# Weight low parts on GpSimd, one joint top-2 search and earlier squares in a two-mixture transformer kernel

### What does this kernel compute?

```
x = x + conv0(ln_c(x))                  # linear attention over 256 positions of an image
t = to_tokens(x)
t = t + ffn0(ln_t(t))                   # 8 experts, top 2 of logits, GELU, no dropping
x = from_tokens(t)
x = x + conv1(ln_c(x))                  # squeeze 1x1, expand 1x1 and 3x3
t = to_tokens(x)
t = t + ffn1(ln_t(t))                   # 16 experts, top 2 with capacity 64, ReLU
return from_tokens(t)

# ffn0
logits = x @ gate_w.T
vals, idx = top_k(logits, 2); w = softmax(vals)
for e in range(8):                      # hidden size 512
    out += comb[:, e:e+1] * (gelu(x @ w1[e].T + b1[e]) @ w2[e].T + b2[e])
```

### What does the change do?

1. `masks0` works on both groups at once: each small operation of the top-2 search in the first mixture covers two groups. The gating order becomes: tokens of both groups, moments of both, values of both, one search, then the positions of both.
2. The 22 squares of the second mixture's first eleven experts, of which 8 stood behind the attention, 8 in the gating and 6 in the first mixture, and part of the first mixture's, move into stretches of the attention. `scales(1)` moves from chunk 18 to the start of the gating.
3. Five of the first mixture's experts are split in the attention (before: six) and three at the overflow branch (before: two).
4. Of the eleven experts split during the first mixture, two stay with VectorE (at the last image of group 0 and at chunk 3). For the other nine ScalarE makes the high part at chunks 5, 9, ..., 37, and GpSimd makes the low part in two operations of 128x1024: it multiplies the float32 weights by their scale in place, and subtracts the high part.
5. ScalarE copies both parts of the first dispatched image, and runs a one-element GELU behind the overflow branch.

```
-        SPLITS0 = {("chunk0", 20 + 3 * n): 1 for n in range(EARLY)}
+        SPLITS0 = {(FIRST_AFTER[IMG - 1], 0): 1, ("chunk0", 3): 1}
+        POOL_SPLITS = {("chunk0", 5 + 4 * n): 1 for n in range(EARLY - 2)}
+        Q_SQUARES, K_SQUARES, ROOT_SQUARES, HIGH_SQUARES, PROJ_SQUARES = 6, 14, 11, 3, 4
...
+            skipped = [e for e in range(E0 + 2, E0 + EARLY)]
             def low_weights(count):
                 for _ in range(count):
-                    e = lows[0]
+                    e = lows[0] if lows[0] < skipped[0] else lows[0] + len(skipped)
...
+            def first_of_both(vals, big, mask):
+                ids = c("expert")[:, 0:E0].unsqueeze(1).broadcast_to([P, G * TL, E0])
+                ties = rt[:, 0, TIES, :].rearrange("p (n e) -> p n e", e=E0)
+                link(v_.tensor_reduce(rs[:, :, big, :], vals, AX_X, ALU.max))
+                link(v_.tensor_tensor(both(TIES), vals, over_experts(rs[:, :, big, :]), ALU.is_equal))
+                link(v_.scalar_tensor_tensor(out=ties, in0=ties, scalar=-1000.0, in1=ids, op0=ALU.mult, op1=ALU.add))
+                link(v_.tensor_reduce(rs[:, :, 7, :], both(TIES), AX_X, ALU.min))
+                return v_.tensor_tensor(both_masks(mask).rearrange("p g (t e) -> p g t e", t=TL), both(TIES),
+                                        over_experts(rs[:, :, 7, :]), ALU.is_equal)
...
-            for n, (step, g) in enumerate(GATING0):
-                low_weights(SPLITS.get(GATING0[n - 1], 0) if n > 0 else 0)
-                if step == "moments":
-                    moments(0, g)
-                elif step == "masks":
-                    token_values(L0, 0, g)
-                    masks0(g)
-                    low_tokens(0, g)
-                elif step == "firsts":
-                    place(L0, 0, g)
-                    if g == 0:
-                        hot(L0, 0, 0, 0)
+            scales(1)
+            for g in range(G):
+                moments(0, g)
+            for g in range(G):
+                token_values(L0, 0, g)
+            masks0()
+            for g in range(G):
+                low_tokens(0, g)
+            for g in range(G):
+                place(L0, 0, g)
...
             overflows(act, overflow_gelu)
+            op(spare[:, 0:1], eps6[:], ACT.Gelu)
...
             overflows(pool, overflow_gather)
+            for e in range(E0 + 2, E0 + EARLY):
+                pool.wait_ge(w_low, 2 * e)
+                pool.wait_ge(w_high, 2 * e + 2)
+                at = BATCH[1][2] + e - BATCH[1][0]
+                scaled = WF[:, at, :].rearrange("p (a n) -> p a n", a=2)
+                nc.gpsimd.tensor_tensor(scaled, scaled, ws[:, e, :].unsqueeze(2).broadcast_to([P, 2, HID]), ALU.mult
+                                        ).then_inc(pool_scaled, 1)
+                pool.wait_ge(pool_scaled, e - E0 - 1)
+                nc.gpsimd.tensor_tensor(W16[:, at - 1, WB:2 * WB], WF[:, at, :], W16[:, at - 1, 0:WB], ALU.subtract
+                                        ).then_inc(w_low, 2)
             gather_all(L0, 0)
```

More of the change, by code:

```diff
@@ L67, in metaformer @@
     BATCH = ((0, E0, LATE + 1), (E0, EARLY, 1), (E0 + EARLY, E1 - EARLY, EARLY + 1))
-    LAG0, LAG1 = 1, 3
     LAG = (4, 3)
@@ L223, in metaformer @@
         consts_set = sm_("consts_set")
+        pool_scaled = sm_("pool_scaled")
         dve_chain = sm_("dve_chain")
@@ L254, in squeezed @@
                         s("bsq")[rows, :])
-        def skewed(names, lag):
-            return [(names[t - g * lag], g) for t in range(len(names) + lag) for g in range(G)
-                    if 0 <= t - g * lag < len(names)]
         IMAGES = [f"image{b}" for b in range(IMG)]
         FIRST_IMAGES = [f"first image{b}" for b in range(IMG)]
-        GATING0 = skewed(["tokens", "moments", "masks", "firsts"], LAG0)
         AFTER = [f"after image{b}" for b in range(IMG)]
@@ L288, in metaformer @@
             ORDER0 += [(FIRST_IMAGES[b], 0), (FIRST_AFTER[b], 0)]
-        first_others[18] = first_others.get(18, []) + [("sums", 1)]
         ORDER0 += with_ticks(0, first_others)
@@ L295, in metaformer @@
         ORDER1 = with_ticks(1, second_others)
-        FIRST_SPLITS, BRANCH_SPLITS = E0 - 2, 2
-        SPLITS = {}
-        SQUARES = {("attention", 0): 8, ("masks", 0): 4, ("masks", 1): 4}
-        SPLITS0 = {("chunk0", 20 + 3 * n): 1 for n in range(EARLY)}
-        SQUARES0 = {("first image3", 0): 2, ("chunk0", 2): 1, ("chunk0", 6): 1, ("chunk0", 10): 1, ("chunk0", 13): 1}
+        FIRST_SPLITS, BRANCH_SPLITS = E0 - 3, 3
+        SPLITS0 = {(FIRST_AFTER[IMG - 1], 0): 1, ("chunk0", 3): 1}
+        POOL_SPLITS = {("chunk0", 5 + 4 * n): 1 for n in range(EARLY - 2)}
+        Q_SQUARES, K_SQUARES, ROOT_SQUARES, HIGH_SQUARES, PROJ_SQUARES = 6, 14, 11, 3, 4
         SPLITS1 = {("chunk1", 10 + n): 1 for n in range(E1 - EARLY)}
         SQUARES1 = {("chunk1", n): 2 for n in range(E1 - EARLY)}
-        assert FIRST_SPLITS + BRANCH_SPLITS + sum(SPLITS.values()) + sum(SPLITS0.values()) + sum(SPLITS1.values()) == E0 + E1
-        assert sum(SQUARES.values()) + sum(SQUARES0.values()) == 2 * EARLY
+        assert FIRST_SPLITS + BRANCH_SPLITS + sum((SPLITS0 | POOL_SPLITS).values()) + sum(SPLITS1.values()) == E0 + E1
+        assert Q_SQUARES + K_SQUARES + ROOT_SQUARES + HIGH_SQUARES + PROJ_SQUARES == 2 * (E0 + EARLY)
         assert sum(SQUARES1.values()) == 2 * (E1 - EARLY)
@@ L404, in tokens @@
                 for h in range(NH):
+                    if i == 0 and g == 1 and h == 1:
+                        pe.wait_ge(scale_ready, 2)
                     for j in range(h * TL // NH, (h + 1) * TL // NH):
@@ L517, in firsts @@
                 pe.wait_ge(late_loaded, 32)
-                pe.wait_ge(masks_ready[g], i + 1)
+                if i == 0:
+                    pe.wait_ge(masks_ready[0], 1)
+                else:
+                    pe.wait_ge(masks_ready[g], 2 - g)
                 positions(g, L.E, 0, BANK).then_inc(pos1_done[g], 1)
@@ L640, in back @@
                         last.then_inc(back_done[g], 1)
-            for step, g in GATING0:
-                if step == "tokens":
-                    tokens(L0, 0, g)
-                elif step == "firsts":
-                    firsts(L0, 0, g)
-                    seconds(L0, 0, g)
+            for g in range(G):
+                if g == 1:
+                    weight_sums(1)
+                tokens(L0, 0, g)
+            for g in range(G):
+                firsts(L0, 0, g)
+                seconds(L0, 0, g)
             pe.wait_ge(over_found, 1)
@@ L720, in _ @@
                     chunk(L0, 0, g)
[L721 to L724, removed]
                 elif step in FIRST_IMAGES:
@@ L814, in _ @@
             act.wait_ge(bq_centred, 3)
+            squares(Q_SQUARES)
             for g in range(G):
@@ L820, in _ @@
                 op(SQ[:, g, :], Q2[:, g, :], ACT.Square).then_inc(q2_ready, 1)
-            squares(8)
+            squares(K_SQUARES - 6)
             for g in range(G):
@@ L829, in _ @@
                 op(qs[:, g, 2, :], U(g)[:, TL:2 * TL], ACT.Sqrt).then_inc(qroot, 1)
-            squares(2)
+            squares(ROOT_SQUARES)
             for g in range(G):
@@ L833, in _ @@
                 op(kn[:, g, 0, :], kn[:, g, 1, :], ACT.Sqrt).then_inc(kroot, 1)
-                high_weights((1, FIRST_SPLITS - 1)[g])
+                high_weights(1)
+            for n in range(FIRST_SPLITS - 2):
+                squares(1 if n < HIGH_SQUARES else 0)
+                high_weights(1)
             for g in range(G):
@@ L837, in _ @@
                 op(SQ[:, g, :], V(g), ACT.Identity, bias=s("bv")).then_inc(attn_ready, 1)
-            squares(SQUARES[("attention", 0)])
+            squares(PROJ_SQUARES)
             def high_tokens(i, g):
@@ L845, in slots @@
             def slots(L, i, g, b):
-                for a in range(1 + b % 2):
+                for a in range(2 if (i, g, b) == (0, 0, 0) else 1 + b % 2):
                     act.wait_ge(xg_done[g], 2 * IMG * i + 2 * b + a + 1)
@@ L849, in slots @@
                        ).then_inc((xgh_ready, xgl_ready)[a][g], 1)
[L851 to L855, removed]
-                elif step == "masks":
-                    high_tokens(0, g)
-                high_weights(SPLITS.get((step, g), 0))
-                squares(SQUARES.get((step, g), 0))
-            for g in range(G):
-                act.wait_ge(top_ready[g], 1)
+            for g in range(G):
+                token_squares(0, g)
+            for g in range(G):
+                std(1, g, 1e-5)
+            for g in range(G):
+                high_tokens(0, g)
+            act.wait_ge(top_ready[0], 1)
+            for g in range(G):
                 op(rs[:, g, 3, :], rs[:, g, 1, :], ACT.Exp).then_inc(exp_ready[g], 1)
@@ L921, in between @@
                 elif step == "masks":
-                    act.wait_ge(top_ready[g], 2)
+                    act.wait_ge(top_ready[g], 2 - g)
```

(32 more changed lines are left out.)

### What did one profiled run look like?

One profiled execution on the slowest core, in us unless ns is written; L12 is line 12 of the kernel. 1 busy time (PEld: TensorE's weight loads), 2 busy tenths in 40 slices (PEclk: granted clock), 3 DMA queues, 4 the chain that ended last, 5 costly groups with the idle time before them and its releaser, 6 DMA issues.

```text
span 425.7 us, 7936 instructions
## 1 busy us (share of the span) xinstructions
PE 329.4 (77%) x3149; PEld 246.6 (58%) x3149; DVE 282.2 (66%) x504; ACT 236.2 (55%) x394; POOL 84.4 (20%) x76
## 2 busy tenths in 40 slices
PE   4999969118479979888889736699896698999923
PEld 1979836112146546556564532388575567999923
DVE  2237894984397799999864577459737965765610
ACT  3368259583857778896565633758744155342400
POOL 0000000000040000067700005760000000578342
PEclk9797899657999999999999956999998899999985
DMA  8992000000000101045520001211000000342421
GB/s 307 410 407 101 2 0 0 0 5 3 0 2 26 52 25 51 26 131 145 148 75 0 26 25 47 52 51 28 26 25 14 25 26 26 82 107 66 125 86 49
DMA packets 25562, 29.83 MB, mean 70 GB/s; under 512 B 2352, under 2 KB 21040, under 8 KB 25520
## 3 DMA queue, kind: packets, MB, share of 16 engines
q1 hardware_dynamic: 22416, 24.01, 16.7%
q0 software_dynamic: 2048, 4.20, 3.9%
q10 hardware_dynamic: 1056, 1.05, 0.8%
HBM read 19.82 MB, written 9.44 MB: 69 GB/s over the span
## 4 chain that ended last, share of the span: by engine, by line
PE 34%; DVE 19%; ACT 10%; issue 6%; DMA 1%; POOL 1%; POOLq 0%; DVEq 0%; ACTq 0%
PE psum L564 7%; PE psum L554 6%; PE psum L576 5%; PE psum L584 5%; PE psum L536 4%; DVE HTF L1238 3%; DVE HTF L1232 3%; PE psum L637 3%; ACT H L880 2%; PE psum L706 2%; DVE XGF L1142 2%; DVE HTF L1247 2%; DVE WF L1061 2%; ACT HTF L895 2%; ACT WF L798 1%
## 5 line engine op out<-in xcount | busy, mean ns | idle before, releaser
L564 PE MATMUL psum<-WF,HTF 128*128 128x128 f16 x1152 | 82.4, 223 | 19.0 <-DVE HTF L1238 17.0
L564 PEld LDWEIGHTS psum<-WF,HTF 128*128 128x128 f16 x1152 | 72.9, 100 | 40.7 <-DVE HTF L1238 25.0
L554 PE MATMUL psum<-XGF,WF 128*128 128x512 f16 (+1 forms) x384 | 79.0, 330 | 9.6 <-DVE HTF L1247 5.2
L1444 POOL DMA_INDIRECT XC<-y_rows,row x32 | 33.1, 1034 | 205.5 <-DMA y_rows<-YS 197.1
L1247 DVE SCALAR_TENSOR_TENSOR HTF<-psum,HTF 128x512 f16<-128x512 f32 x64 | 44.0, 690 | 38.0 <-ACT HTF L895 37.8
L895 ACT ACTIVATE HTF<-psum 128x512 f16<-128x512 f32 x64 | 38.0, 595 | 49.9 <-PE psum L576 27.5
L880 ACT ACTIVATE H<-psum,sm,pre_scale 128x512 f32<-128x512 f32 x64 | 49.4, 774 | 28.7 <-PE psum L554 28.6
L1238 DVE SCALAR_TENSOR_TENSOR HTF<-H,hid_scale,HTF 128x1024 f16<-128x1024 f32 x32 | 42.5, 1330 | 7.7 <-ACT HTF L886 4.9
L554 PEld LDWEIGHTS psum<-XGF,WF 128*128 128x128 f16 x384 | 33.7, 99 | 22.6 <-DVE HTF L1247 6.9
L848 ACT ACTIVATE XGF<-psum 128x1024 f16<-128x1024 f32 x24 | 24.5, 1022 | 29.3 <-PE psum L536 28.6
L1444 POOL DMA_INDIRECT SQ<-y_rows,row x32 | 35.0, 1094 | 9.7 <-issue 9.7
(11 more groups left out here) (176 smaller groups left out, 478.6 us busy)
## 6 DMA issues: line engine op xcount, KB each, us to landing
WF<-in_l1w SPq DMA_DIRECT2D x16, 512.0 KB, 15.8
WF<-in_l0w SPq DMA_DIRECT2D x8, 512.0 KB, 11.8
y_rows<-YS SPq DMA_DIRECT2D x16, 256.0 KB, 2.3
y_rows<-YS SPq DMA_DIRECT2D x32, 128.0 KB, 1.8
X<-in_x ACTq DMA_DIRECT2D x2, 512.0 KB, 6.0
out<-X SPq DMA_DIRECT2D x4, 256.0 KB, 2.5
sm<-in_small SPq DMA_DIRECT2D x1, 638.5 KB, 6.6
cst<-in_const SPq DMA_DIRECT2D x1, 576.0 KB, 8.4
```

Of the source, the lines that this page charges most:

```text
L554: last = mm(psum[:, bank * BANK + k * L.SPU:bank * BANK + (k + 1) * L.SPU], weight(L, e, wp, (st * L.CPS + k) * P), XG[:, xp, u * L.SPU:(u ...
L564: last = mm(psum[:, bank * BANK + t * P:bank * BANK + (t + 1) * P], HT[:, v, hp, ch * L.SPU + t * P:ch * L.SPU + (t + 1) * P], weight(L, e ...
L1444: nc.gpsimd.indirect_dma_start(out=buf[:, j, :], out_offset=None, in_=src, in_offset=bass.IndirectOffsetOnAxis(ap=at[:, j:j + 1], axis=0), ...
```

### How fast was the old version?

| | |
|---|---|
| time, median of 3 (range) | 431.84 us (427.11 to 442.38) |
| the profiled execution | 427.5 us, span 425.7 us |
| busy share of the span | TensorE 77%, VectorE 66%, ScalarE 55%, GpSimd 20% |
| VectorE busy, 110 to 130 us (first chunks) | 16.60 of 20 us |
| VectorE busy, 130 to 150 us | 14.89 of 20 us |
| VectorE busy, 150 to 170 us | 19.14 of 20 us |
| VectorE busy, 170 to 190 us | 19.23 of 20 us |
| VectorE busy, 190 to 210 us | 18.31 of 20 us |
| TensorE busy in the same four (130 to 210 us) | 19.04, 16.00, 17.63, 17.32 us |
| matmuls of the up product, three for a chunk | 33 in 124 to 146 us, 92 in 154 to 204 us |
| granted TensorE clock, 110 to 230 us | 1.00 |
| GpSimd's gathers for the first group | up to 207 us, begin once its last rows are stored |

### Faster or slower?

The kernel now needs 4.3% more time.

The changed kernel takes 447.27 us (median of 4 runs, 444.7 to 449.25) against 429.52 us for the kernel before (median of 4 runs, 427.11 to 442.38; three of them are those of the table further up): a ratio of 1.043 with a 95% interval of 1.032 to 1.054. It is slower by 17.7 us. The ratio leaves out the run of 442.38 us, a slow one. The profiled execution has a span of 446.1 us against 425.7 us, 20.4 us more.

What follows compares the result with a forecast made beforehand. It took VectorE to bound the kernel in the first mixture. About 5 us saved ahead, 14 to 20 us lost in the chunks and about 4 us gained behind chunk 37 made net +9 us: 441 us, range 429 to 451.

Steps and rivals of the forecast that it cites:

- The main cause: Chunks 5 to 37 of the first mixture: VectorE stands still during GpSimd's eighteen SBUF operations, 34 to 36 us; 14 to 20 us slower.
- The forecast of a gain: First mixture: GpSimd's operations fall mostly into VectorE's waits and beside its PSUM operations, 13 us of relief reach TensorE; 424 us.
- The step that failed: Behind chunk 37: VectorE is rid of five experts, 7.5 us, of which TensorE lets about 4 us through as gain.
- late gathers: GpSimd's later gathers could add a few us instead; named as a possibility.
- Ahead of the mixture: Before the first mixture: joint search, early GELU table load and fewer attention splits together save 5 us.
- The three terms: Ahead of the mixture: joint search some 2 us, early GELU table load 1.3 us, fewer attention splits 1 to 2 us saved.

### Why was the prediction right on the direction and too small in size?

**The main cause, as forecast: while GpSimd reads SBUF, VectorE's splits stand still.** The prediction said that VectorE stands still for nearly the whole of a GpSimd operation when both use SBUF operands, and that the eighteen GpSimd operations for the nine experts would cost 14 to 20 us between chunks 5 and 37. From the first GELU to the eighth expert's rows (the start of VectorE's write of them) the changed kernel took 85.1 us, the kernel before 68.2: 16.9 us more. With GpSimd kept busy nearly as long, with the same waits and signals, but writing constants (memsets, each region twice) instead of reading operands, the stretch took 66.6 us: so reading costs 18.5 us. With the nine low parts on VectorE at the same chunks it took 71.1 us, and the whole kernel 429.6 instead of 447.3 us. VectorE's two split operations show it one by one: means of 1698 and 1055 ns in the changed kernel, 1330 and 618 ns with the low parts on VectorE. Over 32 of each that is 11.8 + 14.0 = 25.8 us longer, for 13.4 us of VectorE work taken away; a part of it lies behind the rows, beside the ninth expert and the identity blocks. In the stretch alone VectorE was busy for 74.8 us against 63.9, 10.9 us more, and the stretches differ by 14.0 us (85.1 - 71.1). The Trainium skill, "SBUF — State Buffer", section "SBUF: two separate sides", says that VectorE and GpSimd share one pair of ports as an exclusive lock for the whole instruction, and that a VectorE operation with two SBUF inputs is held only by a GpSimd operation that reads SBUF. The traces agree with both halves: 2.97 us beside a reading operation, 1.28 us beside memsets.

**The forecast of a gain, and why it did not come.** The strongest way to be faster was that GpSimd's operations fall into VectorE's waits and 13 us of relief reach TensorE, for 424 us. The condition failed: up to the eighth rows 13 of VectorE's splits took longer than their plain durations, by 20.7 us together, and TensorE waited for them for 15.1 us, against 7.4 us in the kernel before and 3.8 us with the low parts on VectorE. Without the standing still, relief there is: the memsets shorten the stretch by 71.1 - 66.6 = 4.5 us. Their kernel took 431.7 us, with gathers that began 11.1 us behind the rows. An estimate with its 40.0 us from the rows to the end of `back` put back to the 30.5 us of the kernel before is 422 us; that was not run, and these kernels leave nine low parts at zero.

**The step that failed: behind chunk 37.** The prediction put 4 us of gain there, because VectorE is rid of five experts, and mentioned late gathers as "a few us" outside of the sum. From the eighth rows to the end of the first group's `back` (the products that add the experts' rows to the tokens) the changed kernel took 38.7 us against 30.5: 8.2 us of loss, a miss of 12 us. GpSimd runs its program in order. Its gathers stood behind the ninth expert's low part and behind the two identity blocks, which the kernel before had made at 119 us; they began 10.0 us after the start of the rows' write, instead of 4.0. The gathers themselves take 23 to 24 us in every run, and TensorE waited 3.2 us for the last of them at `back`. With the identity blocks first and the ninth expert behind the gathers the stretch took 30.1 us.

Nor could the relief pay there. In the kernel before TensorE waited only 0.3 us for the last gathered rows, and the chain of work that ended last did not pass through the gathers, but through the chunks; its longest piece there is (start, length, what)

```profile
206.96 4.56 DVE HTF L1232
```

a split of VectorE beside the identity blocks of group 1. But the gathers' own path is as long as the stretch: 4.0 us to the first gather, 22.1 to the start of the last, 3.3 to its landing and 1.2 for the last products, together about 30.5 us. Both paths ended within 0.3 us of each other, so quicker chunks alone would have saved almost nothing up to the end of `back`.

**Ahead of the mixture: as forecast, in part perhaps by luck.** The prediction added up 5 us for the joint search, the early GELU table load and the fewer splits; the first GELU starts 4.8 us earlier (106.5 against 111.3 us). In the other runs with the same order it starts at 105.1 to 106.6 us, and once at 110.1. In that one and in the kernel before the granted clock was still 0.50 from 95 to 100 us; in the others it was 0.76 or more. So part of the 4.8 us can be an earlier return of the clock, and whether the new order brings that about was not tested. With the low parts on VectorE and the splits late, what is left of the change takes 420.6 us, 0.985 of the kernel before (0.975 to 0.994). With the splits at chunks 5 to 37 the same kernel takes 429.6 us: eight of the nine then fall ahead of the eighth rows, in place of five (71.1 against 67.9 us), and the gathers wait for these rows. The three terms, and the moved squares, were not run apart.

**The sum.** Forecast: -5, +14 to +20, -4, together +9 us (the middle of the range gives +8) and 441 us. Spans measured: -4.8, +16.9, +8.2, together +20.4 us; the medians differ by 17.7 us, about twice the forecast. The range of 429 to 451 us held the 447.3 us because the cost in the chunks had the right size, and in spite of the wrong sign behind chunk 37. The size in the chunks has luck in it: by the eighth rows only eight of the nine experts were through, each with 4.6 us of GpSimd instead of the 3.8 to 4.0 of the forecast, and TensorE ran in part at the lower clock, which no term had.

**What stays open.** From the first GELU to the eighth rows the mean granted clock was 0.90 in the changed kernel, 0.95 with the memsets made twice and 1.00 in the kernel before. For the same products (about 550 matmuls) TensorE was busy for 63.7, 58.2 and 55.5 us. Of the 18.5 us by which the stretches of the first two differ, 5.6 us are thus longer work of TensorE and 13.0 us more idle time of it. Whether at full clock the 5.6 us would have been saved, or spent waiting for VectorE, was not separated.

### What carries over to other kernels?

Before work goes to GpSimd, count what its SBUF reads cost VectorE: here 18 operations of 2.3 us took 13.4 us of work off VectorE, and VectorE's splits took 25.8 us longer in all. Ask what GpSimd already does late in the kernel: its program is in order, and anything put ahead of its gathers delays the first product that needs them. When a stage ends with a fixed chain (here rows, gathers, back), look for the work that only has to be done by later and put it behind that chain's start: the same nine splits on VectorE gave 429.6 us at chunks 5 to 37 and 420.6 us at chunks 23 to 47.

### What did the hardware show beyond the forecast?

A VectorE operation of one SBUF operand can be held even by a memset, but briefly. In the run with every memset made twice, VectorE's small operation on 8 elements and GpSimd's memset read:

```profile
145.40 0.83 DVE L1186 TENSOR_SCALAR rs<-rs 128x8 f32<-128x8 f32 x1
```

```profile
145.25 0.95 POOL L1502 MEMSET WF<- 128x1024 f16 x1
```

It took 0.83 us, and ended when the memset did (146.2 us); in the changed kernel the same operation took 0.15 us at 151.7 us, with GpSimd between two operations. The split's first half (L1249, a 128x512 operation of one tensor) took 0.86 us at 150.67 in the memset run, but 0.48 us at 158.19, also beside memsets: not every one is held. What decides it was not tested.

And in the second mixture of the kernel before, VectorE's split reads PSUM and one SBUF tensor, and is not held by a reading GpSimd operation. VectorE, then GpSimd:

```profile
283.01 0.69 DVE L1247 SCALAR_TENSOR_TENSOR HTF<-psum,HTF 128x512 f16<-128x512 f32 x1 [0.56 <-ACT HTF L895]
```

```profile
282.76 1.90 POOL L1455 TENSOR_TENSOR rt<-cst,gate 128x1024 f32<-128x1024 f32 x1
```

The split at 283.01 us takes 0.69 us inside a GpSimd operation of 1.90 us, and the one at 278.92 us, with no such operation beside it, takes 0.69 us too.
